# A cross-attention and quantised-FFN kernel: a reordered prologue, projections over 128 rows, reciprocals by halves

**Trace summary.** The page is one execution under the profiler, slowest core; times in us unless marked ns, Lnnn a source line. Parts: engine busy times, 40 slices in busy tenths (PEclk is TensorE's granted clock), DMA queues, the critical chain, the costliest instruction groups (busy, mean ns, idle before and its releaser), DMA issues.

```text
span 182.1 us, 2921 instructions
## 1 busy us (share of the span) xinstructions
PE 173.9 (95%) x891; PEld 143.5 (79%) x891; DVE 140.6 (77%) x325; ACT 131.3 (72%) x278; POOL 126.8 (70%) x131
## 2 busy tenths in 40 slices
PE   7899999999999999999999999999999999998783
PEld 3564678888888889888888898888888888897431
DVE  6686668969956894879878948798879679948784
ACT  3376997778877884778778847787877788756532
POOL 5298399889968887689987855899688665624010
PEclk9999999999999999999999999999999999999999
DMA  5677910080026000620080006300400000000001
GB/s 155 178 200 209 236 46 4 0 239 20 0 80 173 0 0 4 201 53 2 0 237 20 2 0 182 75 0 0 129 0 2 4 0 0 0 0 4 2 0 50
DMA packets 8331, 11.41 MB, mean 63 GB/s; under 512 B 4276, under 2 KB 6516, under 8 KB 8316
## 3 DMA queue, kind: packets, MB, share of 16 engines
q1 hardware_dynamic: 7900, 10.83, 22.7%
q10 hardware_dynamic: 416, 0.40, 0.8%
HBM read 10.97 MB, written 0.23 MB: 62 GB/s over the span
## 4 chain that ended last, share of the span: by engine, by line
PE 84%; DVE 6%; DMA 3%; ACT 2%; issue 1%; POOL 1%; SPq 1%; DVEq 0%; POOLq 0%; ACTq 0%
PE p_n L1025 11%; PE p_sw L998 11%; PE p_n L1033 11%; PE p_n L1027 11%; PE p_sw L1006 11%; PE p_sw L999 11%; PE p_m L984 10%; DMA ctxT_in<-ctxT_d 3%; PE p_n L1039 2%; PE p_m L968 1%; DVE h_flat L893 1%; PE p_n L968 1%; PE p_sw L1097 1%; PE p_n L1097 1%; ACT q_hi L473 1%
## 5 line engine op out<-in xcount | busy, mean ns | idle before, releaser
L358 POOL TENSOR_TENSOR e_lo<-e_full,e_hi 125x448 fp32r<-125x448 f32 x48 | 55.8, 1162 | 27.2 <-ACT e_full L522 25.0
L657 DVE TENSOR_REDUCE chunk_max<-p_m 112x1 f32<-112x500 f32 x84 | 56.2, 672 | 21.9 <-PE p_m L984 20.8
L519 ACT ACTIVATE e_hi<-p_sw 125x448 fp32r<-125x448 f32 x96 | 52.4, 546 | 28.3 <-PE p_sw L1006 28.2
L998 PE MATMUL p_sw<-q_hi,ctxT_lo 96*125 96x448 f32 x96 | 35.9, 374 | 0.7 <-ACT silu L476 0.4
L1025 PE MATMUL p_n<-e_hi,ctx_hi 125*128 125x448 f32 x96 | 36.1, 376 | 0.0
L1006 PE MATMUL p_sw<-q_hi,ctxT_hi 97*125 97x448 f32 x96 | 35.5, 369 | 0.0
L999 PE MATMUL p_sw<-q_lo,ctxT_hi 96*125 96x448 f32 x96 | 35.1, 366 | 0.0
L1033 PE MATMUL p_n<-e_lo,ctx_hi 125*128 125x448 f32 x96 | 35.1, 365 | 0.0
L1027 PE MATMUL p_n<-e_hi,ctx_lo 125*96 125x448 f32 x96 | 35.0, 365 | 0.0
L672 DVE TENSOR_TENSOR e_lo<-p_n,e_hi 125x448 fp32r<-125x448 f32 x48 | 29.5, 614 | 4.2 <-ACT p_n L536 4.2
L984 PE MATMUL p_m<-ctxT_hi,q_hi 96*112 96x500 f32 x84 | 32.2, 391 | 0.0
(11 more groups left out here) (242 smaller groups left out, 199.6 us busy)
## 6 DMA issues: line engine op xcount, KB each, us to landing
ctx_in<-ctx_d SPq DMA_DIRECT2D x8, 504.0 KB
ctxT_in<-ctxT_d SPq DMA_DIRECT2D x7, 562.5 KB, 5.9
ctxT_in<-ctxT_d SPq DMA_DIRECT2D x3, 187.5 KB, 5.0
ctx_in<-ctx_d SPq DMA_DIRECT2D x8, 58.5 KB
q_hi<-maxima SPq DMA_DIRECT2D x28, 0.4 KB, 1.9
wout<-wout_d SPq DMA_DIRECT2D x1, 256.0 KB, 8.2
wqkT<-wqkT_d SPq DMA_DIRECT2D x1, 224.0 KB, 4.9
wvT<-wvT_d SPq DMA_DIRECT2D x1, 192.0 KB, 6.8
```

The costliest lines, as they stand in the source:

```text
L358: pool.tensor_tensor(e_lo[:, k, :], e_full[:, k, :], e_hi[:, k, :], ALU.subtract)\
L519: act.activation(e_hi[:, k, :], p_s[n % 2][0:KT, 0:HQ], ACT.Exp, scale=SCALE)\
L657: dve.reduce_max(chunk_max[:, c // NM, c % NM:c % NM + 1], p_mb[c % NM][0:GQ, 0:MC], AX.X)\
L998: pe.matmul(o, ctxT_lo[b % 2][:, keys], q_hi[0:C, b, :], start=True, stop=False)
```

**Old kernel.**

| what | value |
| --- | --- |
| median of 3 runs (183.59 to 187.56) | 183.7 us |
| the profiled execution's own time | 184.08 us |
| its span, first to last instruction | 182.1 us |
| TensorE (PE) busy | 173.9 us, 95% |
| VectorE / ScalarE / GpSimd busy | 140.6 / 131.3 / 126.8 us |
| granted TensorE clock | 1.00 of full speed |

**Computes.**

```
q = (x @ Wq).reshape(b, n, HEADS, DIM_HEAD)
k = (context @ Wk).reshape(b, m, HEADS, DIM_HEAD)
v = (context @ Wv).reshape(b, m, HEADS, DIM_HEAD)
sim = jnp.einsum('bihd,bjhd->bhij', q, k) * SCALE
attn = jax.nn.softmax(sim, axis=-1)
out = jnp.einsum('bhij,bjhd->bihd', attn, v).reshape(b, n, HEADS * DIM_HEAD)
return out @ Wout + bout
...
xq = _act_fake_quant(x, clip_x[0])
gate = jnp.einsum('bsh,ih->bsi', xq, _weight_fake_quant(w_gate))
up = jnp.einsum('bsh,ih->bsi', xq, _weight_fake_quant(w_up))
h = _act_fake_quant(jax.nn.silu(gate) * up, clip_down[0])
return jnp.einsum('bsi,hi->bsh', h, _weight_fake_quant(w_down))
...
x = x + _L0_xattn_ref(_layernorm(x, axis=-1), ctx_768, ...)
x = x + _L0_ffn_ref(_layernorm(x, axis=-1), ...)
```

**Change tried.** Three things are changed.

**Prologue.** Group 0's third chunk stands behind group 1's first queries. The queries of head groups 2 and 3 are copied to q_hi one group at a time. The chunks of group 3 follow those of group 2 at once; the rows, queries and the first two scores of tile 0, which stood before and between, come behind them. Newton's steps for the normalisation of pairs 1 to 3 move from VectorE to GpSimd. LOOP_QUERIES puts queries 4 and 5 behind tile 0, 6 behind tile 1, 7 behind tile 2 (before: tiles 0, 1, 3, 5), and ScalarE and VectorE split them a tile later. The plan of batch 1's chunks is (0, 0, 1, 0, 1, 2, 2, 2, 2, 2); the second and third piece of batch 1's context are rounded behind tiles 2 and 4. More filler matmuls.

**Projections.** attn and wvo get 128 rows. Heads 0 to 2 and 4 to 6 keep rows 0 to 95; the 96 rows of heads 3 and 7 are laid in three parts of 32 under them, into rows 96 to 127. Six matmuls over 128 rows then stand for eight over 96, in project and project_late. VectorE writes each batch's attn in four products, and ScalarE packs wvo with three copies in batch 2. weights_vo moves by two tiles, the projections by one, the residual steps behind them by one or more.

**Reciprocals.** normalise_last takes the reciprocals of each half for itself, and both engines copy each half for itself.

The diff, cut:

```
-FIRST_CHUNK_PLAN = (0, 0, 1, 1, 1, 1, 2, 2, 2, 2)
+FIRST_CHUNK_PLAN = (0, 0, 1, 0, 1, 2, 2, 2, 2, 2)
-LOOP_QUERIES = (0, 1, 3, 5)
+LOOP_QUERIES = ((4, 5), (6,), (7,))
+PACKED = [(g, j) for g in range(2) for j in range(3)]
...
-            pool.wait_ge(s.inverted, 1)
-            pool.tensor_copy(inv_t[64:C, :], inv_t[0:32, :]).then_inc(s.inv_third, 1)
+            for k in range(2):
+                blocks = slice(k * (HQ // 64), (k + 1) * (HQ // 64))
+                pool.wait_ge(s.inverted, k + 1)
+                pool.tensor_copy(inv_t[64:C, blocks], inv_t[0:32, blocks]).then_inc(s.inv_third, 1)
...
-            act.activation(pair0(q_hi, slice(4, H)), by_batch(p_s[1][0:C, 0:HQ]), ACT.Copy).then_inc(s.first_q_hi_made, 2)
+            for g in range(2, G):
+                act.activation(pair0(q_hi, slice(2 * g, 2 * g + 2)), by_batch(first_q[g]), ACT.Copy).then_inc(s.first_q_hi_made, 1)
...
+                if b == 2 and t in (1, 2, 5):
+                    j = t // 2
+                    act.activation(wvo[C:128, :, j, :], wvo[32 * j:32 * j + 32, :, 3, :], ACT.Copy).then_inc(s.wvo_copied, 1)
...
-                if n in (0, 2):
-                    ctxT1_hi(1 + n // 2)
+                if n in (2, 4):
+                    ctxT1_hi(n // 2)
...
-                    dve.tensor_tensor(pair[:, :, par, :], p_o[par][0:C, 0:HQ].rearrange("p (h i) -> p h i", i=S),
-                                      inv[:, :].rearrange("p (h i) -> p h i", i=S), ALU.mult)\
-                        .then_inc(s.attn_made, 1)
+                    if b < B - 2:
+                        last = dve.tensor_tensor(pair[0:C, :, 0:3, par, :], heads[:, :, 0:3, :], factors[:, :, 0:3, :], ALU.mult)
+                        for j in range(3):
+                            rows = slice(32 * j, 32 * j + 32)
+                            last = dve.tensor_tensor(pair[C:128, :, j, par, :], heads[rows, :, 3, :], factors[rows, :, 3, :],
+                                                     ALU.mult)
...
-                if b == 1 and c < 3:
-                    pe.wait_ge(s.last_q_lo_made, (1, 2, 4)[c])
+                if b == 1 and c < 3:
+                    pe.wait_ge(s.last_q_lo_made, (1, 6, 4)[c])
...
-                for h in range(H):
-                    last = pe.matmul(p_o[1][0:TOK, 0:D], attn[:, h, :, :].rearrange("c b i -> c (b i)"), wvo[:, h % 2, h // 2, :],
-                                     start=(h == 0), stop=(h == H - 1))
+                if p == 0:
+                    pe.wait_ge(s.wvo_copied, 5)
+                for n, (g, j) in enumerate(PACKED):
+                    last = pe.matmul(p_o[1][0:TOK, 0:D], attn[:, g, j, :, :].rearrange("c b i -> c (b i)"), wvo[:, g, j, :],
+                                     start=(n == 0), stop=(n == 5))
...
-                elif h >= 6:
-                    pe.wait_ge(s.last_q_lo_made, 2 * h - 9)
+                elif h == 6:
+                    pe.wait_ge(s.last_q_lo_made, 3)
+                elif h == 7:
+                    pe.wait_ge(s.last_q_lo_made, 2)
...
-            first_max_chunks(0)
+            first_max_chunks(0, (0,))
+            busy(3, p_s[0], 128)
+            first_max_chunks(0, (1,))
...
             first_queries(1)
+            first_max_chunks(0, (2,))
```

More of the change, by code:

```diff
@@ L482, in ctxT1_hi @@
                     .then_inc(s.ctxT1_hi_made, 1)
+            ctxT1_hi(0)
             row_copy(0)
-            ctxT1_hi(0)
-            for h in range(3):
-                split_q(h)
+            split_q(0)
+            split_q(1)
             row_copy(1)
+            split_q(2)
             split_q(3)
@@ L728, in normalise_last @@
                 columns(*halves[1])
-                invert()
+                invert(*halves[0])
+                invert(*halves[1])
                 rows(*halves[0])
@@ L802, in _ @@
                             group(nb, c // NM)
-                    if b == 0 and t - 1 in LOOP_QUERIES:
-                        split_q_lo(4 + LOOP_QUERIES.index(t - 1))
+                    if b == 0 and 0 < t <= len(LOOP_QUERIES):
+                        for h in LOOP_QUERIES[t - 1]:
+                            split_q_lo(h)
                     if n and (n - 1) % T in LO_DVE:
@@ L816, in _ @@
                         normalise(b - 1, (b - 1) % 2, t - 3)
-                    if b in (2, 4) and t >= T - 3:
-                        for step in ((0,), (1,), (2, 3))[t - (T - 3)]:
-                            residual((b - 2) // 2, step)
+                    if b in (2, 4) and t >= T - 2:
+                        residual((b - 2) // 2, t - (T - 2))
+                    if b in (3, 5) and t == 0:
+                        residual((b - 3) // 2, 2)
+                        residual((b - 3) // 2, 3)
                     if b in (3, 5) and t == 9:
@@ L955, in _, with first_max_chunks @@
             pe.transpose(p_mb[2][:, 0:TOK], xn[:, 0, :], ident[0:TOK, 0:TOK]).then_inc(s.xnT_made, 1)
-            busy(4, p_x, 128)
-            def first_max_chunks(g):
+            busy(9, p_x, 128)
+            def first_max_chunks(g, pieces=range(NM)):
                 pe.wait_ge(s.first_q_hi_made, g + 1)
@@ L962, in first_max_chunks @@
                     pe.wait_ge(s.first_max_made, g - 1)
-                for k in range(NM):
+                for k in pieces:
                     if g == 1 and k == 2:
@@ L1046, in project_late @@
                 pe.matmul(p_o[0][0:TOK, 0:D], ident[0:TOK, 0:TOK], xb[:, p, :], start=True, stop=False)
-                for h in range(H):
-                    last = pe.matmul(p_o[0][0:TOK, 0:D], attn_late[:, h, :, :].rearrange("c b i -> c (b i)"),
-                                     wvo[:, h % 2, h // 2, :], start=False, stop=(h == H - 1))
+                for n, (g, j) in enumerate(PACKED):
+                    last = pe.matmul(p_o[0][0:TOK, 0:D], attn_late[:, g, j, :, :].rearrange("c b i -> c (b i)"),
+                                     wvo[:, g, j, :], start=False, stop=(n == 5))
                 last.then_inc(s.late_projected, 1)
@@ L1058, in project_last @@
                     pe.wait_ge(s.last_attn_made, min(1 + h // 2, 3))
-                    last = pe.matmul(p_x[0:TOK, 0:D], attn[:, h, :, :].rearrange("c b i -> c (b i)"), wvo[:, h % 2, h // 2, :],
-                                     start=False, stop=(h == H - 1))
+                    last = pe.matmul(p_x[0:TOK, 0:D], attn[0:C, h // 4, h % 4, :, :].rearrange("c b i -> c (b i)"),
+                                     wvo[0:C, h // 4, h % 4, :], start=False, stop=(h == H - 1))
                 last.then_inc(s.projected, 1)
@@ L1161, in _ @@
                     max_chunk(nb, c)
-                if b in (2, 4) and t == 8:
+                if b in (2, 4) and t == 9:
                     project((b - 2) // 2)
-                if b == 0 and t in LOOP_QUERIES:
-                    query(4 + LOOP_QUERIES.index(t))
-                if b == 1 and t == 9:
+                if b == 0 and t < len(LOOP_QUERIES):
+                    for h in LOOP_QUERIES[t]:
+                        query(h)
+                if b == 1 and t == 11:
                     weights_vo()
```

96 lines of the change are left out of this document (52 added, 44 removed).

**Estimate beforehand.** TensorE was taken to bound the kernel, full in the loop, with waits only in prologue and tail. Prologue 0.39, projections 0.87 and reciprocals 0.12 sum to 1.38 us off, so the median falls from 183.7 to 182.3, range 181.4 to 183.3.

**Outcome.** The kernel now needs 0.82% less time.

The changed kernel takes 181.95 us in the median (181.83 to 182.32), the kernel before on the same chip 183.64. The ratio is 0.9918, 95% interval 0.9905 to 0.9931: 1.5 us less (1.3 to 1.7), within 2%. The forecast was 182.3, the range 181.4 to 183.3. TensorE is busy in 173.2 us (96%), VectorE in 145.2 (81%), ScalarE 133.7, GpSimd 128.1.

The account below looks back on a forecast made before the run.

Parts of the forecast that it names:

- prologue, to tile 8's score: Prologue: tile 0's finishing score 0.44 us earlier, with the balance of waits -0.05, gives 0.39 us.
- projections, to tile 95's score: Loop: two projections of 12 passes instead of 16 save 0.44 us each on TensorE, 0.87 us in all.
- reciprocals, to the output: Tail: the first half's reciprocal need not wait, 0.10, and a shorter row, 0.02; 0.12 us, bounds 0 and 0.25.
- VectorE's price: Loop: four products of attn instead of one cost VectorE 0.5 to 0.7 us more per batch, in six batches.
- The cover: Loop: VectorE's dearer products hide behind TensorE, since chunks need only the maximum three chunks before; costed at nothing.
- the rival "slower": Loop: VectorE's four products hold up six batches with no cover, 2.8 us more, 186.5 us; chance 0.03.
- the step "covered": Prologue: first maximum some 0.4 us later, covered by VectorE's idle 0.67 before the third maximum.
- The new waits: First tiles: TensorE waits ahead of query 6, 0.33 us, and ahead of the chunk of tile 5, 0.38 us.
- The old ones: First tiles: TensorE's old waits of 0.56 us at 21.17 and 0.1 at 25.67 go.
- The balance: First tiles: old waits gone less new waits come, 0.66 - 0.71 = -0.05 us.
- the rival "no new waits": First tiles: neither new wait bites, the prologue gives 1.1 us, sum 2.09, 181.6 us; chance 0.2.
- Newton: Prologue: five Newton steps on GpSimd, 2.0 us, fit its idle 2.25, so the last normalised row comes no later.

Follow-up runs that it names:

- experiment 1: Changed kernel with its projections unpacked again to eight products over 96 rows; ratio to the kernel before 0.9989 (0.9956 to 1.0022).
- experiment 2: Kernel before with the reciprocals by halves and nothing else; ratio to the kernel before 0.9989 (0.9977 to 1.0001).
- experiment 0: Changed kernel run once more with no edit; ratio to the kernel before 0.9932 (0.9905 to 0.9960).
- experiment 3: Changed kernel with one ScalarE copy of the queries of four heads again instead of two copies; ratio to the kernel before 0.9935 (0.9922 to 0.9948).
- experiments 6 to 8: Changed kernel with query 4's copy between tile 0's exponentials (0.9904), weighted sums ahead of chunks in tiles 4 and 5 (0.9903), both edits (0.9914, 181.72 us).
- Experiment 4: Changed kernel with Newton's steps for pairs 1 to 3 back on VectorE; ratio to the kernel before 0.9923 (0.9907 to 0.9940).

**Why the prediction held, step by step.**

| step | predicted | profiled pair | first 8 us taken out |
| --- | --- | --- | --- |
| prologue, to tile 8's score | 0.39 | 0.55 | 0.33 |
| projections, to tile 95's score | 0.87 | 0.95 | 0.93 (experiment 1: 0.98) |
| reciprocals, to the output | 0.12 | 0.26 | 0.26 (experiment 2: 0.25) |
| sum | 1.38 | 1.76 | 1.52 |

The last column sets experiment 0 against experiment 2 (old prologue and loop), one execution each, and for the reciprocals against the kernel before. It agrees with the measured 1.5 (1.3 to 1.7).

**Projections: right.** A pass over 128 rows costs what one over 96 does; a projection holds TensorE 1.23 us (68.77 to 70.00) instead of 1.66, and experiment 1 gives that back. Some 0.07 to 0.1 beyond the passes I can't assign to one place.

**VectorE's price: wrong in size, harmless.** Predicted 0.5 to 0.7 per batch, measured 0.85. The old product was put in with its recorded 0.61, while the next instruction starts 0.53 behind its start, and the chunk's maximum behind the last small product is held too (the products end at 48.71, it starts at 48.74).

**The cover: wrong in its reason.** That the price costs nothing was right; the room behind it was not. I named the chunks' banks, three tiles, and as the point of decision some 3 us. For those banks that was not far off: with the products three times VectorE is 0.85 + 1.93 = 2.78 us late, and the chunk waits 0.23, so they give way at about 2.5 (an estimate from these numbers). But another limit comes first, through ScalarE's second exponential, at 0.85 + 0.9 = 1.75 in batch 1. The rival "slower" got its small chance for a margin of 2.3 to 2.5 us above the predicted price; 0.9 was left in batch 1, and another 0.97 us of VectorE's work per batch costs 3.0 us in all.

**Prologue: right in its mechanism, by terms that cancelled.** The last maximum follows the third end to end, as predicted: 1.64 from start to start. That order of the chunks was not put back in a run of its own, nor were the new places of the queries and of the context's pieces; what they do is read from the traces. But of the two copies' gain (0.24, experiment 3) the new order in front takes 0.2 (group 1's chunks at 2.09 against 1.87 in experiment 2, the one trace of the old order with early pieces), which the step "covered" left out; the third maximum is only 0.03 earlier, and the finishing score 0.30, not 0.44. That the profiled score, 17.29, lies so near the predicted 17.38 is luck: the profiled pair shows 0.54 since the execution of before lost 0.7 to a late context piece and that of the change 0.4 to a slow start. The new waits cost 0.82 (0.44, 0.26, and 0.12 ahead of tile 4's chunk, which I missed). The old ones cost 0.82 too, not 0.66: query 7's is 0.16, and one of 0.10 ahead of query 4 was missed. The balance was 0, predicted -0.05, so here too errors cancelled. The trace refutes the rival "no new waits"; experiments 6 to 8 show that a move or two would have made most of it true.

**Newton: right.** Experiment 4 shows nothing either way.

**Reciprocals: mis-sized, at the upper bound of the range given.** I took the wait of 0.10 and 0.02 for a shorter row; experiment 2 shows 0.17 for the start, which comes under the second transpose, and 0.08 for the rest.

**What was asked for in advance.** The maxima are end to end but for the third, which still waited 0.28; the last ends at 15.89, not near 16.1. The reciprocal has no idle time before it, and the windows show no idle time of TensorE in the loop.

**What to carry to other kernels.**

Price a step by the distance of starts, and find its cover by following every consumer of the engine that gets the work, one hop further than the nearest: the tightest one here sat behind another engine and a single bank. Before trusting a mark in one execution's first microseconds, count from an event behind the input transfers, and see whether a second execution agrees. Waits that a reordering leaves are often removed by moving a copy or a sum past one neighbour.
